# Rule groups spread over later steps, and slot arithmetic moved behind the first layernorm, in a one-layer language tower

## The chip, the cores and the metric

The kernel runs on one core of one Trainium2 chip. The metric is the device time of one execution in microseconds; the kernel before was run three times.

## The reference, cut to what matters

Eight batches of 512 tokens. Each token's embedding (64 wide, from a table of 8000) is multiplied by one of 100 rule matrices (64x64). Which one is looked up by token. Then come attention with 8 heads and a top-2 mixture of 8 experts, both on a layernorm of the residual h.

```
h = einsum('bsd,bsde->bse', base_embeddings[x], rule_transform[token_rules[x]])
n = layernorm(h)
scores = einsum('bhtr,bhur->bhtu', n @ Q[h].T, n @ K[h].T) / sqrt(64)
h = h + einsum('bhtd,hde->bte', softmax(scores) @ n, VO)
n = layernorm(h)
h = h + sum over the top-2 experts e of w[t, e] * (relu(n @ W1[e] + b1[e]) @ W2[e] + b2[e])
```

## The kernel before, in words

**Rule stage.** Tokens are sorted by their rule, so that TensorE multiplies 64 tokens of one rule at a time. There are 32 chunks of 128 tokens. The first 8 chunks (batches 0 and 1) make part 0 of the sort, the other 24 (batches 2 to 7) part 1. GpSimd gathers the embeddings (`fetch`, L535), VectorE computes for each token its position in the sorted order (`look`, `starts`, `slots`), GpSimd scatters the embeddings by position into DRAM (`place`, L543), and they are loaded back in groups of 512 tokens into `e_in` (`load_pair`, L413). `slots(1, 1)` computes positions of chunks 8 to 15, `slots(1, 2, 2)` of chunks 16 to 31; both are generators that stop after each piece. A piece of `slots(1, 1)` is `sel` (L837), its sum (L839), four small operations, four more, and the last six with the positions (L856). GpSimd waits for positions 2 (`pos_ok`) ahead of chunk 8 and for positions 3 ahead of chunk 16, and its loads of `e_in` stand behind the last scatter in its queue.

A group g is worked on in two ring items: `rT` (TensorE turns `e_in`, L1146, ScalarE copies to `eT`, L705) and `rule` (TensorE applies the rule matrices, L1155, VectorE copies `y_out`, L1022, GpSimd stores it, L418). Part 0 has 15 groups and runs by itself ahead of everything else. Part 1 has 19 groups that run as items within the attention steps. When all of part 1 is stored, GpSimd gathers the rows of batch 2, then 3, into `hbuf` (`bring`, L551); those of batches 0 and 1 are gathered behind part 0.

**Steps.** The main loops of all engines run over b from -2 to 8 and k from 0 to 15. A step (b, k) holds two score tiles per batch in flight for the row maxima (TensorE L1303, or L1261 for the first 16; VectorE's maximum L1016), two score tiles transposed (L1278) with ScalarE's exp (L684), the PV matmuls (L1319), and the ring items that `aux_at(b, k)` lists. Where the text says step k without more, it is step (0, k). Score tile n of the maxima is computed in step (b, k) with n = 2(16b + k + 12), and n + 1: tiles 26 and 27 belong to step 1, 28 and 29 to step 2. TensorE runs them up to one tile ahead of VectorE with two banks. From tile ONE to tile TWO there is only bank 3, since bank 4 serves the ring, and tile n waits for maximum n - 1.

**Ring items.** `R_AT` gives the step of each group's items: `rT` of g and `rule` of g - 1 together. The first two items of a step run ahead of its PV matmuls, the others behind its second score tile. `xT` transposes the layernorm's output of a batch (TensorE L1203, ScalarE L711, VectorE L1026); `proj` is a pair of matmuls (L1207, L1208), ScalarE's cast to `qk_h` (L753) and VectorE's rest `qk_l` (L1083). `x_at` and `proj_at` give their steps, `N_AT` that of the layernorm of a batch on VectorE, of which four of seven pieces run in one step of b = 0, ahead of the step's two maxima and its ring items. Layernorm 0 runs ahead of step (-2, 0).

**SP's queue.** Behind the last `qk_l` of batch b + 2 SP issues six DMAs for each of four head pairs (`stack`, L465 and L468), the last six behind the copy of `srow` (L490). ScalarE's cast of the next batch's projection waits for all of them, as it writes `qk_h` again.

Of the kernel before, what the change touches and what calls it, by code (L numbers as in the profile page):

```python
# [44 lines left out]
def lm_tower_kernel(nc, ids_in, table, rules, weights, consts, out, dims):  # L45
# [33 lines left out]
    with ctx:  # L79
# [112 lines left out]
        XT, PROJ, MT, RT, VO_STEPS = 4, (5, 6, 7, 8), (13, 5), 6, (9, 11, 13, 14)  # L192
# [50 lines left out]
                    + [("back", f, 0), ("back", f, 1), ("fold", f, J), ("fold", f, J + 1)] + [("down", f + 1, p) for p in range(NE // 2)]  # L243
                    + [("back", f, 2), ("fold", f, J + 2), ("back", f, 3), ("fold", f, J + 3)])

        R_AT = [(0, 1 + g // 3) for g in range(6)] + [(0, 3)] * 8 + [(0, 4 + g // 3) for g in range(6)]

        def x_at(nb):

            return {1: (0, 2), 2: (0, 12)}.get(nb, (nb - 2, XT))  # L250

        def proj_at(nb):

            return {1: ((0, 2), (0, 2), (0, 3), (0, 3)), 2: ((0, 13), (0, 13), (0, 14), (0, 14))}.get(
                nb, [(nb - 2, k) for k in PROJ])

        def aux_at(b, k):

            todo = []
            groups = [a for g in range(TOTAL - BASE[1] + 1) if R_AT[g] == (b, k)  # L260
                      for a in ([("rT", BASE[1] + g, 0)] if g < NG[1] else []) + ([("rule", BASE[1] + g - 1, 0)] if g else [])]
# [8 lines left out]
            if k in BACK and 0 <= b - 3 < B:  # L270
                todo.append(("back", b - 3, BACK.index(k)))
            todo += [("xT", nb, 0) for nb in range(B) if x_at(nb) == (b, k)]
            todo += [("proj", nb, i) for nb in range(B) for i in range(4) if proj_at(nb)[i] == (b, k)]
            if k == XT2 and 0 <= b - 2 < B:
                todo.append(("xT2", b - 2, 0))
# [24 lines left out]
        r0, r1 = slot["rT", BASE[1], 0], slot["rule", TOTAL - 1, 0]  # L300
        place_of[r0:r1 + 1] = [(6, 7, 4)[n % 3] for n in range(r1 + 1 - r0)]
        in_four = max(n for n in range(r0, r1 + 1) if place_of[n] == 4)
        ONE, TWO = 26, 36

        def ring(a):
            return bank[place_of[slot[a]]]
# [458 lines left out]
        def _(dve):  # L765
# [3 lines left out]
            def link(ins):  # L769

                linked[0] += 1
                ins.then_inc(S["dve_chain"], 1)
                dve.wait_ge(S["dve_chain"], linked[0])
# [22 lines left out]
            def look(i, q):  # L796

                c0, c1 = q * QC, (q + 1) * QC
                lo = SPAN[i][0]
                rf, rt = rule[:, 0, c0:c1], rule[:, 1, c0:c1]  # L800
                dve.wait_ge(e_got[q], 16 * QC)
                link(V.tensor_copy(rf, etok[:, c0:c1, D].bitcast(I32)))
                wrap_clamp(rf, rt, NR)
                yield
                V.tensor_tensor(oh[:, c0 - lo:c1 - lo, :], ramp_f[:, 0:NR].unsqueeze(1).to_broadcast([128, QC, NR]),
                                rf.unsqueeze(2).to_broadcast([128, QC, NR]), ALU.is_equal).then_inc(S["oh_ok"], 1)
                dve.wait_ge(S["oh_ok"], q + 1)
                yield
                w = c1 - lo
                link(V.tensor_tensor(same[:, :, 0:w], rule[:, 0, lo:c1].unsqueeze(1).to_broadcast([128, QC, w]),  # L810
                                     rf.unsqueeze(2).to_broadcast([128, QC, w]), ALU.is_equal))
                link(V.tensor_tensor(same[:, :, w - QC:w], same[:, :, w - QC:w], earlier, ALU.mult))
                yield
                link(V.tensor_reduce(rank[:, c0:c1], same[:, :, 0:w], AX.X, ALU.add))
                link(V.tensor_copy(rule_i[:, c0:c1], rf))
# [4 lines left out]
            def starts(i):  # L820

                dve.wait_ge(S["ranked"], i + 1)
                link(V.tensor_scalar(cnt_i[:, 0, :], tot, 1.0, -1.0, ALU.max, ALU.add))
                link(V.tensor_scalar(cnt_i[:, 1, :], cnt_i[:, 0, :], SHIFT, None, ALU.logical_shift_right))
                link(V.tensor_copy(more, cnt_i[:, 1, :]))
                link(V.tensor_tensor_scan(ends, more, zero_nr[:], 0.0, ALU.add, ALU.add))
                link(V.tensor_tensor(first, ends, more, ALU.subtract))
                link(V.scalar_tensor_tensor(key, first, float(B * T), cum, ALU.mult, ALU.add))

            def slots(i, q, parts=1):  # L830

                c0, c1 = q * QC, (q + parts) * QC
                lo = SPAN[i][0]
                both, nth, ahead, at_in, past, gap, tile_, hi, mid, low, two = (slot_i[:, j, 0:c1 - c0] for j in range(11))
                for p in range(parts):
                    at_ = c0 - lo + p * QC
                    link(V.tensor_tensor(sel[:], oh[:, at_:at_ + QC, :], key.unsqueeze(1).to_broadcast([128, QC, NR]), ALU.mult))  # L837
                    yield
                    link(V.tensor_reduce(slot_f[:, p * QC:(p + 1) * QC], sel[:], AX.X, ALU.add))  # L839
                    yield  # L840
                link(V.tensor_tensor(both, slot_f[:, 0:c1 - c0], rank[:, c0:c1], ALU.add))
                link(V.tensor_scalar(nth, both, SHIFT, (B * T >> SHIFT) - 1, ALU.logical_shift_right, ALU.bitwise_and))
                link(V.tensor_scalar(ahead, both, (B * T).bit_length() - 1, None, ALU.logical_shift_right))
                link(V.tensor_scalar(at_in, both, TS - 1, 2, ALU.bitwise_and, ALU.logical_shift_left))
                yield
                link(V.tensor_tensor(past, nth, ahead, ALU.add))
                link(V.scalar_tensor_tensor(gap, past, float(NR - 1), rule_i[:, c0:c1], ALU.add, ALU.subtract))
                link(V.scalar_tensor_tensor(past, nth, 1.0, gap, ALU.min, ALU.mult))
                link(V.tensor_tensor(tile_, past, rule_i[:, c0:c1], ALU.add))
                yield  # L850
                link(V.tensor_scalar(hi, tile_, 2, None, ALU.logical_shift_right))
                link(V.tensor_scalar(low, tile_, 3, None, ALU.bitwise_and))
                link(V.tensor_scalar(mid, hi, float(NG[i]), float(NG[i] * 512 + 256), ALU.is_lt, ALU.mult))
                link(V.scalar_tensor_tensor(two, hi, 512.0, mid, ALU.mult, ALU.add))
                link(V.scalar_tensor_tensor(two, two, float(-NG[i] * 512), at_in, ALU.add, ALU.add))
                V.tensor_tensor(pos[:, c0:c1], two, low, ALU.add).then_inc(S["pos_ok"], 1)  # L856
                dve.wait_ge(S["pos_ok"], q + 1)

            def tile_rules(i):

                link(V.tensor_scalar(cnt[:, 4, :], ends, part_f[:, 0:1], None, ALU.is_le))
                link(V.tensor_reduce(trule[:], cnt[:, 4, :], AX.X, ALU.add))
                V.tensor_scalar(trule[:], trule[:], float(NR - 1), float(D), ALU.min, ALU.mult).then_inc(S["trule_ok"], 1)
                dve.wait_ge(S["trowed"], i + 1)
                V.tensor_copy(trow[:, i, :], bank[5][0:1, 0:128]).then_inc(S["trow_ok"], 1)

            def run(steps):

                for _ in steps:
                    pass  # L870
# [16 lines left out]
            later = look(1, 2)  # L887
# [5 lines left out]
                    next(later, None)  # L893
            run(look(1, 3))
            starts(1)
            run(slots(1, 1))

            def layernorm(b, done):

# [86 lines left out]

            gating = iter(())
            norms = []
            N_AT = {1: (0, 0), 2: (0, 10), 3: (0, 15)}
            for b in range(-2, B + 1):  # L990
                if b == -2:
                    run(layernorm(0, "xn_ready"))
                    later = slots(1, 2, 2)
                for k in range(16):

                    if (b, k) == (-2, 9):
                        run(later)
                    if (b, k) == (-1, 15):
                        tile_rules(1)
                    for _ in range({1: 1, 2: 1, 5: 1, 7: 1}.get(k, 0) if b == -2 else 0):  # L1000
                        next(later, None)
                    if k == 0 and 0 <= b - 2 < LAST - 1:
                        norms.append(layernorm(b - 2, "xn2_ready"))
                    norms += [layernorm(nb, "xn_ready") for nb in range(1, B) if N_AT.get(nb, (nb - 3, 8)) == (b, k)]
                    for _ in range(4 if b == 0 else 3 if b == LAST else 1):
# [362 lines left out]
```

## Time and profile before

| | us |
|---|---|
| median of 3 runs | 592.44 (588.3 to 593.71) |
| the profiled execution | 592.44 |
| its span | 590.4 |
| TensorE busy | 498.6 (84%) |
| VectorE busy | 417.8 (71%) |
| ScalarE busy | 280.3 (47%) |
| GpSimd busy | 228.2 (39%) |

The span goes from the first to the last instruction on the core. PE is TensorE, DVE VectorE, ACT ScalarE, POOL GpSimd, SPq the DMA queue of SyncE.

### The profile page before, as it was taken

Reading aid. Unit: us, or ns where it says so; the run is one execution under the profiler, and the core shown is the slowest. Engines: PE = TensorE matmul, PEld = TensorE weight load, DVE = VectorE, ACT = ScalarE, POOL = GpSimd, SP = SyncE. Lnnn points to the kernel's source line nnn. Section 1 sums busy time; section 2 is a strip of 40 time slices with the busy share of each in tenths; the row PEclk is TensorE's granted clock in tenths of the full one; section 3 lists DMA queues with packets and bytes.
Section 4 is the critical chain, followed back from the end, with each engine's and each line's share of the span. In section 5 each row is a group of like instructions: output and inputs, shape, how many; then the busy total and the mean of one; then the engine's idle time right before and its main releaser. Section 6 shows DMA issues by size and latency. Waiting matters only on the chain.

```text
span 590.4 us, 9478 instructions
## 1 busy us (share of the span) xinstructions
PE 498.6 (84%) x2764; PEld 272.0 (46%) x2764; DVE 417.8 (71%) x1008; ACT 280.3 (47%) x562; POOL 228.2 (39%) x375
## 2 busy tenths in 40 slices
PE   0169337876889899999999999999999899999984
PEld 0037314354534344455445534544454455576663
DVE  6644688753376869889698869968865975755477
ACT  0205110245444454565645565555556455556773
POOL 5787376624262002502551253133122513281542
PEclk9997855589897899999999999999999999999988
DMA  8826218426710724404402340422045000000000
GB/s 232 317 81 192 80 26 184 121 73 194 210 45 12 161 56 107 119 2 108 116 5 59 76 100 2 108 64 54 3 107 118 1 2 12 2 11 1 11 2 18
DMA packets 21791, 47.05 MB, mean 80 GB/s; under 512 B 6248, under 2 KB 11576, under 8 KB 21680
## 3 DMA queue, kind: packets, MB, share of 16 engines
q1 hardware_dynamic: 15408, 32.23, 22.3%
q0 software_dynamic: 4752, 8.20, 4.9%
q10 hardware_dynamic: 1584, 6.03, 3.2%
q8 instruction: 25, 0.41, 0.3%
q14 instruction: 22, 0.18, 0.1%
HBM read 9.97 MB, written 11.01 MB: 36 GB/s over the span
## 4 chain that ended last, share of the span: by engine, by line
PE 59%; DVE 19%; issue 7%; POOL 6%; ACT 3%; DMA 3%; SPq 3%; DVEq 0%; ACTq 0%; POOLq 0%
PE bank L1319 14%; PE bank L1303 10%; PE bank L1278 7%; DVE mx L1016 4%; PE bank L1226 4%; PE bank L1248 4%; PE bank L1155 4%; POOL ctxT L535 3%; PE bank L1220 2%; PE bank L1146 2%; PE bank L1221 2%; PE bank L1330 2%; DVE r_sb L1078 1%; SPq L465 1%; POOL emb_sorted L543 1%
## 5 line engine op out<-in xcount | busy, mean ns | idle before, releaser
L1016 DVE TENSOR_REDUCE mx<-bank 128x1 f32<-128x512 f32 x256 | 170.7, 687 | 59.1 <-PE bank L1303 54.5
L604 POOL TENSOR_TENSOR r_sb<-r_sb 128x256 f32<-128x256 f32 x174 | 90.6, 521 | 244.7 <-DVE r_sb L1096 164.1
L684 ACT ACTIVATE prob<-bank 128x512 f32<-128x512 f32 x256 | 138.8, 596 | 71.5 <-PE bank L1278 59.0
L1319 PE MATMUL bank<-prob,xa 128*64 128x512 f32 x448 | 124.1, 633 | 0.0
L1303 PE MATMUL bank<-ks,qs 96*128 96x512 f32 x240 | 112.2, 471 | 12.1 <-DVE mx L1016 12.0
L1303 PEld LDWEIGHTS bank<-ks,qs 96*128 96x128 f32 x240 | 46.5, 195 | 121.4 <-issue 103.9
L1278 PE MATMUL bank<-qs,ks 97*128 97x512 f32 x224 | 78.5, 433 | 0.0
L747 ACT ACTIVATE r_sb<-bank,stay 128x512 f32<-128x512 f32 x56 | 37.1, 687 | 44.8 <-PE bank L1221 44.6
L1278 PEld LDWEIGHTS bank<-qs,ks 97*128 97x128 f32 x224 | 39.5, 198 | 15.4 <-issue 10.5
L1319 PEld LDWEIGHTS bank<-prob,xa 128*64 128x64 f32 x448 | 22.6, 137 | 37.5 <-issue 35.2
L551 POOL DMA_INDIRECT hbuf<-y_sorted,pos x32 | 31.3, 978 | 20.2 <-DMA y_sorted<-y_out 11.5
L535 POOL DMA_INDIRECT ctxT<-in_table,ids x32 | 32.4, 1011 | 13.5 <-issue 9.3
L543 POOL DMA_INDIRECT emb_sorted<-ctxT,pos x32 | 32.4, 1011 | 12.8 <-issue 9.6
L1248 PE MATMUL bank<-stay,ctxT 128*128 128x128 f32 x256 | 33.7, 276 | 0.1
L1248 PEld LDWEIGHTS bank<-stay,ctxT 128*128 128x128 f32 x256 | 32.4, 191 | 2.2 <-ACT negm L758 0.4
L753 ACT CAST qk_h<-bank 128x512 fp32r<-128x512 f32 x32 | 18.4, 588 | 26.8 <-PE bank L1208 24.1
L1220 PE MATMUL bank<-xs,w_h 128*128 128x512 f32 (+1 forms) x72 | 29.8, 419 | 0.0
L1226 PE MATMUL bank<-r_sb,stay 128*64 128x512 f32 x112 | 27.8, 606 | 1.6 <-ACT r_sb L747 1.6
L1155 PE MATMUL bank<-r_sb,eT 128*64 128x64 f32 (+1 forms) x544 | 26.6, 249 | 2.5 <-DVE y_out L1022 0.9
L1083 DVE TENSOR_TENSOR qk_l<-bank,qk_h 128x512 fp32r<-128x512 f32 x32 | 21.7, 688 | 9.9 <-ACT qk_h L753 9.6
L1096 DVE TENSOR_TENSOR r_sb<-bank,rsum 128x512 f32<-128x512 f32 x30 | 20.7, 691 | 10.4 <-PE bank L1248 7.4
L1221 PE MATMUL bank<-xs,w_l 128*128 128x512 f32 (+1 forms) x72 | 27.0, 380 | 0.0
(173 smaller groups left out, 676.1 us busy)
## 6 DMA issues: line engine op xcount, KB each, us to landing
qs<-qk_h SPq DMA_DIRECT2D x64, 128.0 KB, 2.5
ks<-qk_h SPq DMA_DIRECT2D x56, 128.0 KB, 2.5
qs<-qk_l SPq DMA_DIRECT2D x32, 128.0 KB, 2.5
ks<-qk_l SPq DMA_DIRECT2D x28, 128.0 KB, 2.5
emb_sorted<-front ACTq DMA_DIRECT2D x4, 608.0 KB, 10.3
y_sorted<-y_out POOLq DMA_DIRECT2D x19, 128.0 KB, 3.4
e_in<-emb_sorted POOLq DMA_DIRECT2D x9, 256.0 KB, 4.1
emb_sorted<-front ACTq DMA_DIRECT2D x3, 640.0 KB, 9.3
```

Source lines behind the costliest of these rows:

```text
L535: nc.gpsimd.indirect_dma_start(etok[:, c, :], None, table, bass.IndirectOffsetOnAxis(ap=ids[:, 1, c:c + 1], axis=0)).then_inc(e_got[c // Q ...
L604: nc.gpsimd.tensor_tensor(a[:, at:at + width], src[:, 0:width], src[:, width:2 * width], ALU.add).then_inc(S["pool_chain"], 1)
L684: nc.scalar.activation(prob[:, step % NPROB, u % 2, :], bank[u % NST][:], ACT.Exp, scale=SC).then_inc(S["exp_done"], 1)
L1016: V.tensor_reduce(mx[:, u // 16, at_:at_ + 1], score_bank(n)[:], AX.X, ALU.max).then_inc(S["mx_done"], 1)
L1155: last = M(out_[half * TS:(half + 1) * TS, c * D:(c + 1) * D], eT[:, g % 2, col:col + TS], r_sb[:, at_:at_ + D] if isinstance(at_, int) el ...
L1220: M(o, w1_h[:, i * HID:(i + 1) * HID], x2, start=True, stop=False)
L1221: M(o, w1_l[:, i * HID:(i + 1) * HID], x2, start=False, stop=True).then_inc(S["up_ps"], 1)
L1226: last = M(out_[64 * t:64 * t + 64, 0:x2_of(b).shape[1]], w2_f[:, 2 * i + t, :], hid_of(b)[:, 2 * i + t, :], start=True, stop=True)
L1248: last = M(out_[:, pair * 128:(pair + 1) * 128], ctxT[:, b % 2, pair, i * 128:(i + 1) * 128], vo_blk[:, pair, :, :].rearrange("p t e -> p ...
L1278: last = M(bank[u % NST][:], keys[:, h, :], qs[:, ub % 2, h, :], start=True, stop=True)
L1303: M(score_bank(n)[:], qs[0:96, nb % 2, h, tt * 128:(tt + 1) * 128], ks[0:96, nb % 2, h, :], start=True, stop=True).then_inc(S["s_ps"], 1)
L1319: last = M(bank[5][64 * hh:64 * hh + 64, :], xa[:, b % XAR, ut, :], prob[:, step, hh, :], start=(ut == 0), stop=(ut == J - 1))
```

## The change

The 20 item places of part 1 go from steps 1 (3), 2 (3), 3 (8), 4 (3) and 5 (3) to steps 2 to 8, three in each and two in the last. The xT of batch 2 goes from step 12 to 13, its projections from steps 13 and 14 to 14 and 15, its layernorm from step 10 to 11. The stretch of tiles with one bank goes from 26 to 36 to 28 to 42. `slots(1, 1)` no longer runs ahead of layernorm 0, but in pieces in steps 1, 2, 5 and 7 of b = -2. The pieces of `slots(1, 2, 2)` that ran there now run in step (-2, 9), but for its first, which comes in step 7.

```diff
-        R_AT = [(0, 1 + g // 3) for g in range(6)] + [(0, 3)] * 8 + [(0, 4 + g // 3) for g in range(6)]
+        R_AT = [(0, 2 + g // 3) for g in range(20)]
...
-            return {1: (0, 2), 2: (0, 12)}.get(nb, (nb - 2, XT))
+            return {1: (0, 2), 2: (0, 13)}.get(nb, (nb - 2, XT))
...
-            return {1: ((0, 2), (0, 2), (0, 3), (0, 3)), 2: ((0, 13), (0, 13), (0, 14), (0, 14))}.get(
+            return {1: ((0, 2), (0, 2), (0, 3), (0, 3)), 2: ((0, 14), (0, 14), (0, 15), (0, 15))}.get(
...
-        ONE, TWO = 26, 36
+        ONE, TWO = 28, 42
...
             starts(1)
-            run(slots(1, 1))
...
-            N_AT = {1: (0, 0), 2: (0, 10), 3: (0, 15)}
+            N_AT = {1: (0, 0), 2: (0, 11), 3: (0, 15)}
...
                     run(layernorm(0, "xn_ready"))
-                    later = slots(1, 2, 2)
+                    later = chain(slots(1, 1), slots(1, 2, 2))
...
-                    for _ in range({1: 1, 2: 1, 5: 1, 7: 1}.get(k, 0) if b == -2 else 0):
+                    for _ in range({1: 1, 2: 1, 5: 2, 7: 1}.get(k, 0) if b == -2 else 0):
                         next(later, None)
```

## Rows read from the trace of the kernel before

**Rows 1.** The page: TensorE's busy tenths and granted clock in 40 slices

```profile
PE   0169337876889899999999999999999899999984
...
PEclk9997855589897899999999999999999999999988
```

**Rows 2.** Windows: length, busy time by engine, mean clock, DMA share, GB/s

```profile
core 0: us, PE busy (x) PEld busy (x) DVE busy (x) ACT busy (x) POOL busy (x), PEclk, DMA share, GB/s
115.75:162.68 46.93, 36.51 (x397) 23.22 (x395) 20.53 (x46) 22.58 (x55) 14.71 (x26) 0.89 0.57 165
148.84:156.40 7.56, 6.91 (x64) 4.14 (x63) 2.47 (x5) 3.05 (x8) 1.61 (x3) 0.71 0.90 244
156.40:162.68 6.28, 4.88 (x66) 3.00 (x62) 2.57 (x5) 3.01 (x8) 1.08 (x2) 1.00 0.54 144
162.68:169.22 6.54, 6.54 (x27) 2.72 (x25) 3.89 (x6) 3.84 (x7) 3.37 (x5) 1.00 0.20 65
176.05:184.73 8.68, 8.23 (x23) 3.48 (x23) 5.27 (x16) 2.29 (x5) 4.42 (x6) 0.61 0.09 18
198.15:201.62 3.47, 3.47 (x9) 1.25 (x8) 2.27 (x8) 1.09 (x2) 0.00 (x0) 0.59 0.88 198
216.00:545.00 329.00, 321.47 (x1531) 166.58 (x1529) 255.43 (x592) 185.97 (x347) 105.07 (x211) 1.00 0.23 53
```

**Rows 3.** Chain of waits, 187 to 214 us: start, us, what

```profile
187.36 0.70 DVE qk_l L1083
...
191.70 1.30 DVE qk_l L1083 x2
...
211.39 2.36 DMA ks<-qk_l
213.85 0.59 ACT qk_h L753
```

**Rows 4.** Timeline of DVE: start, us, engine, line, operation [idle before]

```profile
69.78 0.99 DVE L837 TENSOR_TENSOR sel<-oh,cnt 128x800 f32<-128x800 bf16 x1
...
75.14 0.42 DVE L910 TENSOR_REDUCE ln_s<-hbuf 128x4 f32<-128x256 f32 x1
...
79.70 0.69 DVE L936 TENSOR_TENSOR xn<-ln_c,ln_s 128x512 f32<-128x512 f32 x1
...
85.04 1.48 DVE L1083 TENSOR_TENSOR qk_l<-bank,qk_h 128x512 fp32r<-128x512 f32 x2 [0.97 <-ACT qk_h L753]
...
87.73 1.48 DVE L1083 TENSOR_TENSOR qk_l<-bank,qk_h 128x512 fp32r<-128x512 f32 x2 [0.33 <-ACT qk_h L753]
...
92.04 2.48 DVE L1016 TENSOR_REDUCE mx<-bank 128x1 f32<-128x512 f32 x4
...
119.33 0.68 DVE L1016 TENSOR_REDUCE mx<-bank 128x1 f32<-128x512 f32 x1
...
162.79 0.43 DVE L1022 COPY y_out<-bank 128x256 f32<-128x256 f32 x1 [0.21 <-PE bank L1155]
...
172.62 0.42 DVE L910 TENSOR_REDUCE ln_s<-hbuf 128x4 f32<-128x256 f32 x1 [0.37 <-DMA hbuf<-y_sorted,pos]
```

**Rows 5.** Timeline of POOL, 71 to 114 us

```profile
71.89 0.95 POOL L551 DMA_INDIRECT hbuf<-y_sorted,pos  x1 [0.30 <-issue]
...
78.17 0.99 POOL L543 DMA_INDIRECT emb_sorted<-ctxT,pos  x1 [0.30 <-issue]
...
92.29 0.98 POOL L543 DMA_INDIRECT emb_sorted<-ctxT,pos  x1 [3.16 <-DVE pos L856]
...
113.80 2.93 POOL L413 DMA_DIRECT2D e_in<-emb_sorted  x4 [1.46 <-DMA emb_sorted<-ctxT,pos]
```

**Rows 6.** The tile hbuf, 60 to 90 us: from issue to landing

```profile
DMA to landing us min/median/max: 2.3/2.4/3.0
```

**Rows 7.** Timeline of PE

```profile
117.51 0.63 PE L1146 MATMUL bank<-cst,e_in 128*128 128x128 f32 x4
...
127.18 0.47 PE L1207 MATMUL bank<-xs,wqk_h 128*128 128x512 f32 x1 [1.50 <-DVE xs L1026]
...
215.22 0.41 PE L1243 MATMUL bank<-cst,srow 8*128 8x8 f32 x4 [1.23 <-DVE qk_l L1083]
```

## The prediction

> **What bounds the kernel now.** I read the page first: how busy each engine is in the 40 slices. TensorE is busy for 84% of the span, but in slices 5 to 11 (59 to 162 us) only 3 to 8 tenths, at half clock in slices 6 to 8; from slice 15 on it is at 9 tenths and full clock [rows 1]. The windows agree: 321.47 of 329 us busy from 216 to 545 [rows 2]. So time is won or lost ahead of 216 us, and what is late there is late at the end, since the long stretch behind it has no slack to give back.
>
> The chain of waits and VectorE's timeline name the links. From 69.78 to 80.4 the chain lies on VectorE: slot arithmetic of the second chunk group, then layernorm 0. At 92.04 VectorE starts the row maxima in the moment the last positions are written. From the last rule group on the chain goes through the copy of y (162.79), store and gathers to layernorm 2 (172.62), its projections (qk_l at 187.36 and 191.70, done at 193.0), 24 stacking DMAs of SP with the last issued at 211.39, ScalarE's cast of the next projection (213.85) and back to TensorE [rows 3, 4]. Each link waits for the one before: a microsecond at one end is one at the other.
>
> **Part 1: the slot arithmetic moves behind layernorm 0.** Layernorm 0 begins at 75.14, right behind the 5.36 us of slots(1, 1) that begin at 69.78 [rows 4]. It can't move by 5.36. The fourth gather of batch 0 is issued at 71.89 [rows 5] and one takes 2.3 to 3.0 us to land, 2.4 in the median [rows 6]: the data are there at 74.3 (74.2 to 74.9), and layernorm gains 0.85 us (0.3 to 0.9). VectorE waits 4.5 us from 69.78 on, and the 5.36 us of work now stand between layernorm 0 and the first maxima.
>
> By the durations of rows 4: layernorm done at 79.55. Steps 1 and 2 (sel and its sum, 1.0 each) to 81.5, then xs (0.7) to 82.2. Of the 14 small operations (5.36 less 2.0, 3.35 together) step 5 runs eight: to 84.1. The first casts are ready about 2.0 us after xs, as before, so the first two qk_l run 84.2 to 85.6. Step 7 runs the last six, which gives positions 2 at 87.1, and the next sel: 88.1. Two more qk_l: 89.5. Step 9 now has sum, sel, sum (3.05) and 14 small ones (2.9, as from 89.2 to 92.04): 95.4. The first maximum moves from 92.04 to 95.4, **+3.4 us**. What gets filled are only the waits of 0.97 and 0.33 us for casts. TensorE has four score tiles ready by then in both kernels and afterwards waits for maxima, so all up to step 1 of b = 0 shifts unchanged. Bounds: +4.1 (5.36 less these waits, nothing gained in front) and, if the whole 5.36 were gained in front, -1.1 (rival C).
>
> GpSimd scatters chunks 8 to 15 from 78.17 on; now positions 2 come at 87.1. Eight scatters and a copy (78.17 to 89.13, where its wait of 3.16 begins) bring it to 98.1, sixteen more and their landing (92.29 to 113.80) to 119.6: the loads of e_in start 5.8 us later [rows 5]. Behind them on GpSimd stand the stores of y and layernorm 1's copy to xa. The first turn came 3.7 us after the first load, at 117.51 [rows 7], so group 0 can be turned from 123.3 on.
>
> **Part 2: the groups go from steps 1 to 5 into steps 2 to 8.** Step 1 then starts at 119.15 without a group. In step 2 tile 28 (ONE = 28) waits for maxima 26 and 27. These stand behind the rest of layernorm 1, over at 119.33 + 3.4 = 122.7, and take 1.3: tile 28 at 124.2, first turns at 124.5. So the later e_in loads are hidden, with 1.2 us to spare; loads 3 us later still would cost 1.8.
>
> Length of the steps [rows 2]: step 5 of before (156.40 to 162.68) took 6.28 us for five ring items and a transpose of maxima, 1.4 of them idle, at full clock; step 4 took 7.56 at a mean clock of 0.71; three steps without groups 6.54, 2.18 each. The new steps 4 to 7 hold six items each. I take 6.3: 25.2 in all, nearest to the step at full clock. The ends are 4.9 (all idle hidden) and 7.56. An item is (6.28 - 1.4 - 2.18) / 5 = 0.5. Step 3 has two projections besides, 7.2. Step 2 from tile 28 on: 1.6 for the rest of its base, 2.5 for five items, 0.5 for the xT transposes, 1.5 of waiting for xs as at 127.18 [rows 7], 1.0 for two projections, and 0.8 (an estimate from the 1.3 by which step 4 was longer than step 5) for a half-clock spell behind such a wait: step 3 starts at 132.1. Step 8 has three items and little idle: 4.2. Sum: 132.1 + 7.2 + 25.2 + 4.2 = 168.7. The last y copy ends 0.5 later, at 169.2, against 163.22 [rows 4]: **+6.0 us**, of which 3.4 are part 1's and 2.6 come of the new places. Step 9 starts slightly earlier than the old one (169.22), but what counts is the end of the groups and how few steps then lie before layernorm 2.
>
> The Trainium skill (TensorE: Matmul & The Clock Gate, HAM oscillation) says that waits between short blocks of matmuls make each block begin at the slow clock, and that the loop should be arranged so that the engine stays busy. The trace bears out such spells: a mean clock of 0.89 from 115.75 to 162.68 [rows 2]. By that rule spreading the groups among score steps is the cure; what that would give is rival B.
>
> **Part 3: layernorm 2 in step 11, projections in 14 and 15.** From the last y copy's end to layernorm 2 it was 9.4 us (163.22 to 172.62) of store, landing and gathers, and VectorE had waited only 0.37 of them [rows 4], since steps 6 to 9 lay between. Now only steps 9 and 10 do, 4.4 us: VectorE is there at about 174 and waits until 178.6, maxima queued behind it, TensorE behind these. From there the order is the old one, a step later: the +6.0 stays. But layernorm 3 remains in step 15. Its first four pieces (about half of the 5.2 us of a layernorm, 75.14 to 80.39, so 2.5) now run ahead of the last two qk_l. From pair to pair of qk_l it took 4.34 (187.36 to 191.70) [rows 3]; now it is 2.5, two maxima of 1.3 and the 1.3 of qk_l: 5.1, **+0.75**. Bounds 0 and 2.5.
>
> Then the 24 DMAs, 20.9 us as before. TensorE, a step ahead, idles about 5 us at their end where it idled 1.23 (215.22) [rows 7]. For that I add a half-clock spell like the step at 198.15, 3.47 us in place of 2.18 [rows 2]: **+1.3**. Bounds: nothing, or the 3.4 of the spell from 176.05 on (8.68 us at a mean of 0.61).
>
> Sum: 6.0 + 0.75 + 1.3 = 8.05. The profiled execution took 592.44 us (its span 590.4 and 2.0 around it) and is the median of the three runs (588.3 to 593.71). Forecast: 592.44 + 8.05 = **600.5 us**.
>
> **Rivals.** B, spreading pays in full: all idle of the group steps is hidden (4.9 each, 1.4 less in step 3, 0.4 in step 8) and step 2 has no spell. The last y copy is at 169.2 - 5.6 - 1.8 - 0.8 = 161.0, 2.2 earlier than before; with 0.75 and no later spell the time is 591.0, not slower. It decides from steps of less than 5.0 us on. For it: 10.4 of 46.93 us idle, and the clock of 0.89 [rows 2]. Against: step 5 idled 1.4 us although score tiles lay between its items; VectorE copies y only behind both maxima of the step, and that stays.
>
> C, layernorm 0 does gain 5.36. Then all is 4.5 earlier: 596.0. Against it: the fourth gather is issued at 71.89, behind 69.78 already [rows 5].
>
> D, the chain as forecast, with more half clock: steps 4 to 7 take 7.56 (+5.0), the last spell costs 3.4 (+2.1): 607.6. For it: step 4 of before. Against: step 5, idle for a fifth of its time, stayed at full clock [rows 2].
>
> **How the numbers follow.** Forecast 0.54 (own range 597.5 to 604), B 0.16, C 0.10, D 0.14, another 0.06. About 1% (5.9 us) is what a measurement of this kernel can tell from no change. Slower than 598.4: the forecast without a low tail of 0.06, D, half of the rest: 0.65. Within 1%: C, most of B, that tail: 0.30. Faster: a B that goes further, 0.05. The range leaves out the last of B and of D: 591 to 607.5.
>
> **What would show it.** VectorE idle from 69.8 to 74.3; first maximum near 95.4; first load of e_in near 119.6; steps with six items of 6.3 us; last y copy near 169; VectorE waiting over 4 us for hbuf ahead of layernorm 2; ScalarE's cast behind the last ks<-qk_l near 220.5, with some 5 us of idle TensorE. It is wrong if the last y copy comes before 165, if group steps take under 5 us, or if TensorE behind 222 us isn't the old one shifted.

## The result, and the profile after

The changed kernel takes 607.26 us (median of 4 runs, 604.77 to 607.82) against 590.37 for the kernel before (4 runs, 588.15 to 593.71). The ratio is 1.0273, 95% interval 1.0206 to 1.034. The change makes the kernel slower by 16.9 us. Direction and chain were forecast; the size is twice the 8.05 us forecast, and the time lies at the very upper end of the stated range, 0.2 us inside it.

The profiled execution took 609.95 us, its span 607.9. It is the longest of the changed kernel's, 17.5 us of span above the one of before. The page of the changed kernel, TensorE's busy tenths and its granted clock in 40 slices (a slice is now 15.2 us):

```profile
PE   0169246876895868999999999999999999999985
...
PEclk9998755577995997999999999999999999999988
```

There are two new holes that [rows 1] do not have: a 5 in the slice that begins at 182 us and a 6 in the one from 213 on. Behind them the kernel is the old one. The windows show it for one stretch of 326.5 us that lies 17.5 us later in the changed kernel, before and after:

```profile
218.50:545.00 326.50, 318.97 (x1521) 165.43 (x1519) 253.17 (x588) 184.27 (x344) 105.07 (x211) 1.00 0.23 53
...
236.00:562.50 326.50, 319.08 (x1520) 165.45 (x1519) 252.89 (x587) 183.32 (x343) 105.20 (x211) 1.00 0.23 53
```

TensorE is busy for 318.97 us before and 319.08 after, with the same number of instructions to within one: nothing is given back there and nothing lost.

VectorE's timeline (start, us, engine, line, operation; in brackets the idle time ahead and what ended it). Lines behind 896 are one lower than before.

```profile
75.24 0.42 DVE L909 TENSOR_REDUCE ln_s<-hbuf 128x4 f32<-128x256 f32 x1 [4.99 <-DMA hbuf<-y_sorted,pos]
...
79.81 0.69 DVE L935 TENSOR_TENSOR xn<-ln_c,ln_s 128x512 f32<-128x512 f32 x1
...
87.76 0.99 DVE L837 TENSOR_TENSOR sel<-oh,cnt 128x800 f32<-128x800 bf16 x1
...
96.42 1.89 DVE L1015 TENSOR_REDUCE mx<-bank 128x1 f32<-128x512 f32 x3
...
175.11 0.75 DVE L1021 COPY y_out<-bank 128x256 f32<-128x256 f32 x2
...
185.55 0.42 DVE L909 TENSOR_REDUCE ln_s<-hbuf 128x4 f32<-128x256 f32 x1 [5.26 <-DMA hbuf<-y_sorted,pos]
```

Layernorm 0 starts at 75.24, where it started before [rows 4], with 4.99 us of waiting for the gathers in front in place of work. The gathers themselves came later in this execution: the first one into hbuf was issued at 68.98, before at 67.48. Counted from it, layernorm 0 starts 1.4 us earlier (6.26 against 7.66) and the first maximum 2.9 us later (27.44 against 24.56). The first maximum is at 96.42, not at 92.04. The last y copy ends at 175.86 (it was 163.22), and layernorm 2 waits 5.26 us for hbuf (it was 0.37).

GpSimd's timeline shows why positions 2 matter: 9.64 us of waiting for them, and the e_in loads 7.5 us later than in [rows 5].

```profile
72.75 0.95 POOL L551 DMA_INDIRECT hbuf<-y_sorted,pos  x1 [0.30 <-issue]
...
88.50 1.11 POOL L543 DMA_INDIRECT emb_sorted<-ctxT,pos  x1 [9.64 <-DVE pos L856]
...
121.30 2.93 POOL L413 DMA_DIRECT2D e_in<-emb_sorted  x4 [1.47 <-DMA emb_sorted<-ctxT,pos]
```

TensorE's timeline. L1277 x2 opens each step; the four of them here are steps 3 to 6:

```profile
125.05 0.47 PE L1302 MATMUL bank<-ks,qs 96*128 96x512 f32 x1 [1.99 <-DVE mx L1015]
125.36 0.61 PE L1145 MATMUL bank<-cst,e_in 128*128 128x128 f32 x4
...
134.34 0.73 PE L1277 MATMUL bank<-qs,ks 97*128 97x512 f32 x2
...
140.90 0.73 PE L1277 MATMUL bank<-qs,ks 97*128 97x512 f32 x2
147.13 0.79 PE L1302 MATMUL bank<-ks,qs 96*128 96x512 f32 x1 [5.49 <-DMA ks<-qk_l]
...
153.83 0.73 PE L1277 MATMUL bank<-qs,ks 97*128 97x512 f32 x2
...
160.32 0.73 PE L1277 MATMUL bank<-qs,ks 97*128 97x512 f32 x2
...
188.98 0.76 PE L1302 MATMUL bank<-ks,qs 96*128 96x512 f32 x1 [6.80 <-DVE mx L1015]
...
229.54 0.59 PE L1242 MATMUL bank<-cst,srow 8*128 8x8 f32 x4 [6.42 <-DVE qk_l L1082]
```

The row that no step of the prediction has is the one at 147.13: TensorE waits 5.49 us for `ks<-qk_l`. This is score tile 32, the first of batch 1, which needs the six DMAs of the first head pair. The chain of waits shows how that wait is made up (start, us, what):

```profile
139.16 0.69 DVE qk_l L1082
...
139.92 0.51 SPq L465
...
143.01 4.07 DMA ks<-qk_l
147.13 0.79 PE bank L1302
```

From the last qk_l of batch 1 (139.85) to tile 32 it takes 7.3 us of issuing and landing. Before, eight groups stood in step 3 between these two, and TensorE came to the tile without a wait. Two lines of the timelines of the kernel before, VectorE's last qk_l of batch 1 and TensorE's tile 32:

```profile
136.54 1.29 DVE L1083 TENSOR_TENSOR qk_l<-bank,qk_h 128x512 fp32r<-128x512 f32 x2
149.86 0.63 PE L1303 MATMUL bank<-ks,qs 96*128 96x512 f32 x1
```

There 12.0 us lay between the two (137.83 to 149.86), and TensorE was busy for 8.1 of them, mostly with rule groups.

The windows of the changed kernel: step 4, steps 5 to 8, and the two half-clock spells behind the long waits.

```profile
140.90:153.83 12.93, 6.79 (x67) 3.73 (x63) 2.47 (x5) 3.29 (x9) 2.75 (x5) 0.74 0.90 221
153.83:160.32 6.49, 5.26 (x68) 3.12 (x64) 2.56 (x5) 3.39 (x10) 3.41 (x8) 1.00 0.99 274
160.32:165.85 5.53, 4.88 (x66) 3.13 (x63) 2.47 (x5) 3.16 (x9) 2.35 (x6) 1.00 0.39 118
165.85:171.38 5.53, 4.88 (x67) 3.15 (x63) 2.47 (x5) 3.75 (x10) 2.14 (x4) 1.00 0.29 98
171.38:175.01 3.63, 3.63 (x46) 2.16 (x42) 1.62 (x3) 1.93 (x5) 0.54 (x1) 1.00 0.31 108
188.98:198.01 9.03, 9.03 (x21) 4.05 (x22) 5.48 (x17) 1.91 (x5) 4.43 (x6) 0.50 0.09 15
229.54:235.84 6.30, 6.30 (x16) 3.46 (x17) 3.38 (x6) 2.97 (x7) 0.00 (x0) 0.50 0.00 0
```

Step 4 takes 12.93 us, the steps like it 5.5 to 6.5. Laid out between the same events of both profiled executions, the 17.5 us are as follows; 1.5 us of the first row are the later first gather of this execution.

| from, to | before | after | more | forecast |
|---|---|---|---|---|
| start, first maximum | 92.04 | 96.42 | 4.4 | 3.4 |
| first maximum, last y copy | 71.18 | 79.44 | 8.3 | 2.6 |
| last y copy, layernorm 2 | 9.40 | 9.69 | 0.3 | 0 |
| layernorm 2, last qk_l of batch 2 | 20.37 | 21.69 | 1.3 | 0.75 |
| that, srow transposes on TensorE | 22.23 | 22.30 | 0.1 | 0 |
| these, end | 375.2 | 378.4 | 3.2 | 1.3 |

The second row needs a caution. Three of the experiments below leave the code up to the last y copy as it is in the kernel before (part 3 alone, and the two issuers on the kernel before and on part 3). In their profiled executions that stretch took 69.6, 66.0 and 68.0 us. The 71.2 us of the kernel before are the longest of the four, so the 8.3 us are a low reading.

### The profile page after: what moved, and what is told of

It reads as the page before. It is cut to its first block, busy times and chain, and to the rows that moved or that the text cites. A ratio compares the mean times of both kernels' runs of the same rounds, so it can differ in the third digit from the quotient of the medians.

```text
span 607.9 us, 9478 instructions
## 1 busy us (share of the span) xinstructions
PE 501.0 (82%) x2764; PEld 272.2 (45%) x2764; DVE 417.0 (69%) x1008; ACT 279.6 (46%) x562; POOL 228.4 (38%) x375
## 4 chain that ended last, share of the span: by engine, by line
PE 58%; DVE 18%; POOL 7%; issue 6%; DMA 4%; ACT 3%; SPq 2%; DVEq 0%; ACTq 0%; POOLq 0%
PE bank L1318 15%; PE bank L1302 11%; PE bank L1277 7%; DVE mx L1015 5%; PE bank L1225 5%; PE bank L1247 4%; PE bank L1154 3%; POOL ctxT L535 3%; PE bank L1219 2%; PE bank L1220 2%; PE bank L1145 2%; DVE r_sb L1077 2%; POOL r_sb L604 2%; PE bank L1329 1%; POOL emb_sorted L543 1%
## 5 line engine op out<-in xcount | busy, mean ns | idle before, releaser
L1277 PE MATMUL bank<-qs,ks 97*128 97x512 f32 x224 | 78.8, 434 | 0.0
L747 ACT ACTIVATE r_sb<-bank,stay 128x512 f32<-128x512 f32 x56 | 37.0, 686 | 44.9 <-PE bank L1220 44.7
L1277 PEld LDWEIGHTS bank<-qs,ks 97*128 97x128 f32 x224 | 39.4, 197 | 15.6 <-issue 10.5
L1095 DVE TENSOR_TENSOR r_sb<-bank,rsum 128x512 f32<-128x512 f32 x30 | 20.7, 690 | 10.4 <-PE bank L1247 7.4
L736 ACT ACTIVATE r_sb<-bank,stay 128x512 f32<-128x512 f32 x28 | 19.2, 687 | 16.4 <-PE bank L1225 16.4
```

The lines of the kernel that those rows point to most:

```text
L1277: last = M(bank[u % NST][:], keys[:, h, :], qs[:, ub % 2, h, :], start=True, stop=True)
```

## The experiments

Theory A: each part has a price of its own, and the missing 5.7 us of the second row are the stacking DMAs of batch 1, laid bare because only three groups stand in step 3. The ratios below are against the kernel before, run beside each experiment on the same chip. Its median was 590.36 us beside part 1 alone, parts 2 and 3 without part 1, part 3 alone and eight groups with TWO = 38; 590.49 beside the runs with GpSimd as second issuer and the groups one step earlier alone; and 588.57 beside eight groups with TWO = 42, five groups, spreading alone and the last combination. The ratio comes from all these runs and not from the medians alone, so it can differ from their quotient.

**Part 1 alone.**

```diff
             starts(1)
-            run(slots(1, 1))
...
-                    later = slots(1, 2, 2)
+                    later = chain(slots(1, 1), slots(1, 2, 2))
```

(with the pieces of the change: two in step 5.)

> Part 1 alone: slots(1, 1) runs in pieces behind layernorm 0, everything else as before. Theory A (each part has its own price; the shift of the first maximum by 4.4 us and of the e_in loads by 7.5 us seen after the change are part 1's): first maximum at 96 to 97 us, first load of e_in near 121; as the first groups stand in step 1 again, TensorE waits for e_in there by some 3 us; the last y copy ends 7 to 8 us later than before and the time is 6 to 9 us above before. Rival B (part 1 costs only the 3.4 us of the prediction, hidden e_in loads): 3 to 4.5 us above before.

594.94 us, ratio 1.0134 (1.0042 to 1.0225): 4.6 us more. From layernorm 0 to the first maximum it took 21.20 us, and 21.18 in the changed kernel; it was 16.90 before. The loads of e_in start at 117.91, with the first maximum at 93.05, and TensorE waits for them in step 1, its timeline says:

```profile
121.27 1.09 PE L1145 MATMUL bank<-cst,e_in 128*128 128x128 f32 x4 [2.91 <-DMA e_in<-emb_sorted]
```

The wait is as expected, but the 4.6 us lie below theory A's 6 to 9 and just above rival B's 3 to 4.5, and the interval of the ratio (2.5 to 13 us) is too wide to choose between them. From the first maximum to the last y copy it took 70.6 us: less than the 71.2 of the kernel before, but 1.0 to 4.6 more than in the three other executions with the same code there. One profile of each can't tell what the wait of 2.91 us adds.

**Parts 2 and 3 without part 1.**

```diff
             starts(1)
+            run(slots(1, 1))
...
-                    later = chain(slots(1, 1), slots(1, 2, 2))
+                    later = slots(1, 2, 2)
```

(against the changed kernel, with one piece in step 5 again.)

> The change without its part 1: slots(1, 1) stands ahead of layernorm 0 again, groups, layernorm 2 and projections at their new places. Theory A (step 4's first score tile of batch 1 waits for stacking DMAs because only three groups lie in step 3): the wait of about 5.5 us at that tile stays, layernorm 2 still waits 5 us for hbuf, time 11 to 14 us above before. Rival C (that wait came of the later scatters and e_in loads of part 1, whose traffic delays the stacking DMAs): the wait falls below 2 us and the time is 4 to 7 us above before.

602.13 us, ratio 1.0221 (1.0154 to 1.0288): 11.8 more. The wait stays, at 6.30 us, though e_in loads start at 112.94 again. This run's rival C, the traffic of part 1, is out. 4.6 and 11.8 make 16.4 of the change's 16.9: within these intervals the parts add up. Its TensorE timeline at tile 32:

```profile
141.23 0.80 PE L1303 MATMUL bank<-ks,qs 96*128 96x512 f32 x1 [6.30 <-DMA ks<-qk_l]
```

**Eight groups in step 3 of the changed kernel**, with TWO = 38 and with TWO = 42.

```diff
-        R_AT = [(0, 2 + g // 3) for g in range(20)]
+        R_AT = [(0, 2)] * 3 + [(0, 3)] * 8 + [(0, 4 + g // 3) for g in range(9)]
...
-        ONE, TWO = 28, 42
+        ONE, TWO = 28, 38
```

> The change with its part 1, but with group places 3, 8, 3, 3, 3 in steps 2 to 6 (the old shape, one step later) and TWO = 38. Theory A: eight groups in step 3 cover the stacking DMAs again, TensorE's wait at the first tile of step 4 is under 1 us, the last y copy ends about 6 us earlier than after the change (near 169.5), layernorm 2 waits for nothing, and the time is 599 to 602. Rival C: the wait stays above 4 us and the time stays within 2 us of the changed kernel's 607.

> The run with eight groups in step 3 of the changed kernel, but TWO = 42 as in the change. Theory A (the gain of 7.7 us over the changed kernel came of the groups' places, not of the shorter stretch of tiles with one bank): within 2 us of that run's 599.6. Rival G (the single bank in steps 7 and 8 costs): 603 or more.

599.58 us (1.0178, 1.011 to 1.0245) and 599.01 us (1.0162, 1.0096 to 1.0228). Both are some 8 us under the changed kernel by the medians, 5.6 and 6.5 by the ratios, and the slowest of their runs (602.31) is under the changed kernel's fastest (604.77). It is so with either TWO: the places do it, the single bank does not. The waits at tile 32 are 0.98 and 0.99 us, and layernorm 2 waits 0.43 and nothing. TensorE's timeline, first with TWO = 38, then with TWO = 42:

```profile
146.73 0.64 PE L1302 MATMUL bank<-ks,qs 96*128 96x512 f32 x1 [0.98 <-DMA ks<-qk_l]
...
147.33 0.79 PE L1302 MATMUL bank<-ks,qs 96*128 96x512 f32 x1 [0.99 <-DMA ks<-qk_l]
```

**Five groups in step 3.**

```diff
+        R_AT = [(0, 2)] * 3 + [(0, 3)] * 5 + [(0, 4 + g // 3) for g in range(12)]
```

> The changed kernel with five groups in step 3 (places 3, 5, 3, 3, 3, 3 in steps 2 to 7). Theory A (groups in step 3 cover the stacking DMAs one for one, about 1.4 us each at the back-to-back rate): the wait at the first tile of step 4 falls from 5.5 to 2.5 to 3.5 us, layernorm 2 waits for hbuf about 3 us instead of 5.3, time 601 to 604. Rival C (the wait is set by something other than the groups in step 3): the wait stays at 5 us or more.

603.08 us, ratio 1.0253 (1.0188 to 1.0318). The time fits, the sizes of the waits do not: 4.73 us at tile 32, where 2.5 to 3.5 were expected, and 3.69 ahead of layernorm 2, where 3 were. Its TensorE timeline:

```profile
143.32 0.80 PE L1302 MATMUL bank<-ks,qs 96*128 96x512 f32 x1 [4.73 <-DMA ks<-qk_l]
```

TensorE is ready for tile 32 at 1.8, 3.9 and 8.6 us behind the last qk_l with three, five and eight groups. But the tile can only start 7.3, 8.6 and 9.6 us behind it (139.85 to 147.13, 134.71 to 143.32, 137.11 to 146.73). More groups cover more, and the transfers land later beside them. That e_in loads and y stores on the same DMA engines are the reason was not tried by itself.

So the wait alone is not the whole price of the places: with five groups it is 0.8 us shorter than with three, but the last y copy comes 3.1 us sooner behind the last qk_l of batch 1 (32.9 us against 36.0), and with eight 6.8 us sooner (29.2). The same stamps show where the rest lies. The stretch from the last qk_l of batch 1 to tile 32 grows by 1.3 us for two more groups in step 3 and by 2.3 for five more. From tile 32 to the last y copy it shrinks from 28.7 to 24.3 and 19.6 us. A group in step 3 thus costs some 0.5 to 0.7 us there and saves about 2 us later. In part this is because the groups then end a step or two sooner, and the score tiles of those steps fill the wait for hbuf, which goes from 5.26 to 3.69 and 0.43 us.

**Spreading alone**, on the kernel before.

```diff
-        R_AT = [(0, 1 + g // 3) for g in range(6)] + [(0, 3)] * 8 + [(0, 4 + g // 3) for g in range(6)]
+        R_AT = [(0, 1 + g // 3) for g in range(20)]
...
-        ONE, TWO = 26, 36
+        ONE, TWO = 26, 40
```

> The kernel before with its groups spread three to a step over steps 1 to 7 (TWO = 40), slots(1, 1) and layernorm 2 where they were. Theory A: a wait of 5 to 6.5 us for the stacking DMAs at the first tile of step 4, another of some 5 us for hbuf ahead of layernorm 2, time 8 to 12 us above before. Rival B (the prediction's: spreading alone costs 2.6 us): 2 to 4 us above before.

601.16 us, ratio 1.0225 (1.0151 to 1.0298): 12.6 more. Both waits are there, 6.84 us at tile 32 and 5.20 of VectorE ahead of layernorm 2; the first and the time lie a little above what was expected. The prediction's 2.6 us for the new places is refuted. The tile in this run's TensorE timeline, and layernorm 2 in VectorE's:

```profile
143.96 0.79 PE L1303 MATMUL bank<-ks,qs 96*128 96x512 f32 x1 [6.84 <-DMA ks<-qk_l]
...
179.09 0.42 DVE L910 TENSOR_REDUCE ln_s<-hbuf 128x4 f32<-128x256 f32 x1 [5.20 <-DMA hbuf<-y_sorted,pos]
```

From the first maximum to the last y copy, the runs with three groups in step 3 took 79.4, 79.3, 79.0 and 78.2 us (the changed kernel, parts 2 and 3, spreading alone, the run with GpSimd's transfers below), the one with five 74.6, and those with eight 66.0 to 72.5, before's 71.2 among them.

**Part 3 alone**, on the kernel before: layernorm 2 in step 11, xT in 13, projections in 14 and 15.

> Part 3 alone: layernorm 2 in step 11, xT in 13, projections in 14 and 15, all else as before. Theory A (the chain from layernorm 2 to the stacking DMAs sets the end, and layernorm 3 now stands ahead of the last qk_l): layernorm 2 starts 2 us later, the last qk_l of batch 2 about 3 us later, time 2.5 to 5 us above before. Rival D (the chain has room, steps only swap places): within 1 us of before.

592.53 us, ratio 1.0057 (1.0015 to 1.0099): 2.2 more, a bit under the expected 2.5 to 5. Layernorm 2 waits for nothing, but TensorE stands 6.46 us behind SP's chain and then runs 5.7 us at half clock. The wait in this run's TensorE timeline:

```profile
212.07 0.59 PE L1243 MATMUL bank<-cst,srow 8*128 8x8 f32 x4 [6.46 <-DVE qk_l L1083]
```

**Two issuers for the stacking DMAs of batch 2.** GpSimd issues the 12 ks transfers, on semaphores of their own, SP the 12 of qs. ScalarE's cast and TensorE's score tiles wait on the new semaphores too (not shown).

```diff
-                for s, src in enumerate((qk_h, qk_h, qk_l) if b else ()):
+                for s, src in enumerate((qk_h, qk_h, qk_l) if b not in (0, 2) else ()):
...
                 if 2 <= b + 2 < B:
                     values(b + 2)
+                if b == 0:
+                    pool.wait_ge(S["qk_lo"], 12)
+                    for g in range(4):
+                        pool.wait_ge(S["exp_done"], 8 * (g + 1))
+                        for s, src in enumerate((qk_h, qk_h, qk_l)):
+                            pool.dma_start(ks[32 * s:32 * s + 32, 0, 2 * g:2 * g + 2, :].bitcast(F32),
+                                           src[32 * g:32 * g + 32, 2:4, :].bitcast(F32)).then_inc(ks_in[g], 16)
```

On the kernel before, on the changed one, and on part 3 alone:

> The kernel before, but the 12 ks transfers of batch 2 are issued by GpSimd instead of SP. Theory A (24 DMAs issued one behind the other by SP hold up ScalarE's cast): the cast waits for nothing, TensorE's 1.23 us of idle ahead of the srow transposes go, time about 1 us below before. Rival: the transfers only run slower side by side and nothing changes.

> The changed kernel with the 12 ks transfers of batch 2 issued by GpSimd. Theory A (of its 17 us, the 6.4 of idle TensorE behind the SP chain and the half-clock spell behind it are real cost, not idle that would come later anyway): idle ahead of the srow transposes under 1 us, no spell of half clock there, time 7 to 9 us below the changed kernel's 607, so 7 to 10 above before. Rival F (what TensorE gains there it loses in a later wait): no more than 3 us below 607.

> Part 3 alone (as the run with layernorm 2 in step 11) with the 12 ks transfers of batch 2 issued by GpSimd. Theory A: the 6.46 us of idle and the half-clock spell of that run (some 2.6 us) go, time 584 to 587, below the kernel before. Rival F: within 2 us of that run's 592.5.

588.81 us (0.9982, 0.9951 to 1.0012), 603.29 us (1.0278, 1.0196 to 1.036) and 591.97 us (1.0039, 1.0008 to 1.0069). On the kernel before, the idle of 1.23 us goes, but no gain can be told. On the changed kernel 4 us are gained by the medians, half of what I expected, and the ratio shows none of it; on part 3, nothing. Theory A falls short here: I took issuing alone to be the limit. SP's timeline in the changed kernel with two issuers:

```profile
208.81 4.39 SPq L466 DMA_DIRECT2D qs<-qk_h  x2
213.24 1.71 SPq L466 DMA_DIRECT2D qs<-qk_l  x1
```

Two transfers now hold SP for 4.39 us, where in the changed kernel one mostly took 0.6. The profile puts 2.4 us of this down to a wait for ScalarE's exp. But SP waits there for 24 of batch 0's 32 score tiles, and GpSimd, which waits for all 32, had issued its last transfers by 210.0; so this looks like slow issue. The windows of both, for most of the time in which SP issues ahead of the copy of srow, first the changed kernel, then this run:

```profile
209.50:219.90 10.40, 10.40 (x43) 4.24 (x40) 7.99 (x15) 5.42 (x10) 0.39 (x1) 1.00 0.85 194
...
206.00:215.70 9.70, 9.70 (x40) 3.91 (x36) 7.33 (x15) 5.12 (x10) 8.31 (x14) 1.00 0.96 227
```

The DMA engines were busy for 0.85 of the first and 0.96 of the second: there was little room for a second issuer. From the last qk_l to ScalarE's cast it is 18.8 us (203.82 to 222.66) instead of 20.9: TensorE's idle falls from 6.42 to 4.32 only. Of these 2.1 us 1.9 are gained behind the copy of srow, where SP issues three transfers in place of six. And in part 3 with two issuers the idle fell from 6.46 to 4.37, but the half-clock spell behind it grew from 5.7 to 10.4 us.

**Groups one step earlier than before**, alone and with the two issuers.

```diff
+        R_AT = [(0, 1 + g // 3) for g in range(6)] + [(0, 3)] * 11 + [(0, 4)] * 3
...
+            return {1: (0, 2), 2: (0, 11)}.get(nb, (nb - 2, XT))
...
+        ONE, TWO = 26, 34
```

(projections of batch 2 in steps 12 and 13, layernorm 2 in step 9.)

> The kernel before with its groups one step earlier: places 3, 3, 11, 3 in steps 1 to 4, TWO = 34, layernorm 2 in step 9, xT in 11, projections in 12 and 13. Theory A (the end of the groups starts the chain that sets the time): the last y copy ends 1 to 2 us earlier against the first gather into hbuf than before's 95.7 us, and the time is 1 to 2 us below before. Rival E (groups back to back in step 3 lose to waits for e_in and y copies what the missing step saves): within 1 us of before.

> Groups one step earlier (places 3, 3, 11, 3, layernorm 2 in step 9) together with the ks transfers of batch 2 on GpSimd, on the kernel before. Theory A: the chain from the last group to batch 2's last qk_l is some 5 us earlier as in the run with the groups alone, and the 1.7 us of idle behind the SP chain with its half-clock spell go: 2 to 4 us below before. Rival F (TensorE is bound by its own work there): within 1 us of before.

Alone: 589.74 us (0.9994, 0.9958 to 1.003), no difference, though the last y copy came 2.0 us sooner behind the first gather into hbuf, as expected (93.7 against 95.7); its cast waits 3.08 us for the same SP chain. Together: 587.06 us, ratio 0.9969 (0.9939 to 0.9999). The idle behind the chain is gone and the clock stays full there. That is 1.5 us below the 588.57 of the kernel before, less than expected; the interval only just leaves out no change. It has the lowest median of all versions, 3% under the changed one by the ratios.

## Why the prediction was right in direction and half in size

- **Layernorm 0 can't gain 5.36 us.** Right: it waited for the gathers. By the clock it starts 0.1 us later than before, but counted from the first gather 1.4 us earlier, more than the 0.85 forecast and its bound of 0.9. The third gather, which took 1.60 us before, took 0.95 here.
- **First maximum +3.4.** 4.4 in the profiled execution, 2.9 counted from the first gather. Layernorm 0 to first maximum took 4.3 longer, and 4.25 was the working's own difference (3.4 and the 0.85 gained in front). The e_in loads, forecast at 119.6, came at 121.3 and were hidden in the changed kernel, as forecast.
- **The new places +2.6.** This is the step that failed. "The new steps 4 to 7 hold six items each. I take 6.3" gave step 4 what it gave the others; it took 12.93. Steps 6 and 7 took 5.53 each, under the 6.3, and step 8 3.63. In step 4 the first tile of batch 1 becomes due, and its operands come over SP some 7 us behind the last qk_l in step 3. In the kernel before the eight groups of step 3 hid that; I counted their idle as waste and did not ask what their length covered. Bounds of 4.9 and 7.56 for a step were taken from steps in which that wait was hidden. The stretch came out 8.3 us longer, not 2.6; the wait of 5.5 us for transfers that the sum put at nothing is nearly all of the difference. Eight groups in step 3 take 8 us off again, and spreading alone costs 12.6.
- **Layernorm 2 waits for hbuf.** Right: 5.26 us on VectorE, forecast 4.6, and 9.7 us from y copy to layernorm, forecast 9.4.
- **+0.75 from layernorm 3 ahead of the last qk_l.** 1.3 measured over that stretch, inside its bounds; from pair to pair of qk_l it took 4.84 us, 0.5 more than the 4.34 before.
- **TensorE idle about 5 us at the end of SP's chain, then a spell.** Right in place. The idle was 6.42 us. The spell was mis-sized: 1.3 forecast, 3.2 from there to the end, by a half-clock spell of 6.3 us, near the upper bound of 3.4. This is the second term that missed.
- **What is late by 216 us is late at the end.** Right: 319.08 and 318.97 us busy in the matching windows.

That the time still fell into the range is luck. Its upper end, 607.5, came from rival D, more half clock in steps 4 to 7. D gave these four steps 30.2 us, and they took 30.5; but three of them ran at full clock in 6.5 us or less, and the fourth stood waiting for transfers. D's number was met by another cause, which no rival named.

Rival B, the cure for the clock, failed twice. The steps of 5.53 us stayed above its 5.0, and they did stay at full clock. But the mean clock of the whole execution did not rise: it was 0.930 before and 0.916 after, and with spreading alone it was 0.919 to 0.931, against 0.928 to 0.945 in the kernel before beside it. The windows show half clock behind the longer waits: 1.00 in steps 5 to 8, 0.50 behind 6.80 and 6.42 us of idle. The Trainium skill (TensorE: Matmul & The Clock Gate, HAM oscillation) tells of matmul blocks that start cold again behind a wait for DMA, and these two waits agree with it. Evenly filled steps are not yet a busy engine.

Open: why the stacking DMAs land 7.3 to 9.6 us behind the last qk_l from run to run; what the wait of 2.91 us for e_in costs with part 1 alone; and why the stretch from the first maximum to the last y copy takes between 66.0 and 71.2 us in four executions of the same code.

## What to carry to other kernels

A block of work that looks bunched may be the cover of a transfer that starts in it. Before moving it, list what becomes due right behind it and when its operands are issued. Work deferred off an idle-looking place is free only if it fits into waits later on; here 1.1 us of 5.36 did (the stretch behind layernorm 0 grew by 4.3). And where one engine's queue issues a chain of transfers, look at how busy the DMA engines are before moving half of them to another issuer: here, at 0.85 busy, it shortened a chain of 20.9 us by 2.1.

## What the runs showed of the hardware

- The length of a half-clock spell is not a fixed price. Behind 4.3 to 7.2 us of idle at the same place of the program it was between 4.1 and 10.4 us in eight kernels, one execution of each. One of the two longest, in the windows view of the run with eight groups in step 3 (TWO = 38):

```profile
218.45:228.95 10.50, 10.50 (x25) 5.18 (x26) 5.96 (x11) 3.98 (x9) 0.00 (x0) 0.50 0.00 0
```

This one stood behind 5.48 us of idle, against a spell of 5.70 us in part 3 alone behind 6.46; so a longer idle did not mean a longer spell. At half clock TensorE was busy without a break in both, so each microsecond of spell costs half of one. The changed kernel bears that out: a spell of 6.3 us, and 3.2 us more from there to the end.
- With two engines issuing 128 KB transfers within SBUF side by side, a pair of SP's took up to 4.39 us to issue, with the DMA engines 0.96 busy. With SP alone single ones mostly took 0.6 us in the same chain, the longest 1.5.
- The front of the kernel up to the first gather into hbuf moves from 65.5 to 69.0 us between executions, also where nothing ahead of it differs. A shift of 1 to 2 us in a later event has to be read from an event of the same execution.
